# Sort levels with a mirrored first compare, denominators brought by transfers, and transposes set between the last expert outputs

## The chip, the cores and the metric

One core of one Trainium2 chip runs the whole program as one launch. The metric is the device time of the launch in microseconds. The kernel before took 3706.38 us (median of 3 runs, 3705.18 to 3707.63).

## The reference

A graph layer and then a mixture-of-experts layer, in float32, over 6250 nodes of 256 features and 200,000 edges:

```python
h = layernorm(x)
q, k, v = split((h @ W_qkv).reshape(nV, 8, 96), 3)            # 8 heads of 32
scores = sum(q[src] * k[dst], -1) / sqrt(32)
e = exp(scores - segment_max(scores, src)[src])
att = segment_sum(e / segment_sum(e, src)[src] * v[dst], src)  # by node, 256 wide
pre = layernorm(att @ W_o + h) * ln1_g + ln1_b
x1 = x + layernorm(gelu(pre @ W_i) @ W_out2 + pre) * ln2_g + ln2_b
xn = layernorm(x1)
gates = softmax(xn @ gW + gb); topw, topi = softmax(top_k(gates, 2))
out = x1 + shared_mlp(xn) + sum over topi of topw * expert_mlp(xn)   # 4 experts, 256-128-64-256
```

The sum of exponentials (the denominator) is kept apart: the attention leaves the unnormalised sums in `attT` [128, 2, nodes] and the denominators in `denT` [8 heads, nodes], and the dense part divides.

## The kernel before, in words

The program has three stages, one after the other, with a barrier between them.

**The sort** (`build_order`). 2^18 keys (an edge's source and target packed into a positive float) lie in `wide` as [128 partitions, 2048] and are sorted by a bitonic network on VectorE. `compare` (L191 to L195) is one layer: a minimum (L194) and a maximum (L195) from one buffer into the other. Levels k = 1 to 11 stay within a partition; level k has k layers of full width (two instructions of 128x1024 each). Directions are made by signs: between levels `scale_where_differ` (L200) multiplies the parts whose direction changes by -1 (L198), so that the compares themselves are always ascending. Levels k = 12 to 18 cross partitions: TensorE transposes the array (`order_turn_ps`, L333 and L341), ScalarE copies it out (L364), VectorE does the crossing layers on the transposed array (`ys`, k - 10 layers), it is transposed back, and VectorE does the layers within a partition (`xs`). All this is done in two halves: `y_done`, `x_done` and `landed` count halves, so that one half is transposed while the other is compared. In y every layer is done by halves (128x512), in x the first seven; the layer of x_bit(2) couples the halves and has full width. TensorE and ScalarE fill the time with the normalised input's projection to q, k and v.

**The attention** (`build_attention`) runs over 362 tiles of 128 rows of 5 edges; GpSimd gathers k and v rows by indirect transfers (L682). Nothing in it is changed.

**The dense part** (`build_dense`) runs over GR = 25 groups of N = 250 nodes, software pipelined: step g does the wide layers of group g, `project` of group g + 1 and the experts of group g - 1. The order on each engine is written out by hand in its `step` function, with semaphores between engines; steps 3 to 22 are a hardware loop of two steps a round. On TensorE a step is: `turn_xn(g-1)` (transposes of the normalised `xn` into `tr_ps`), `spread_sums(g+1)` (two matmuls of `denT` with `spreader` that repeat each head's denominator over its 32 rows, into `den_ps`, L1368), `turn_pre(g)` (transposes of `pre` into the same `tr_ps`), `gate_logits(g-1)`, `wide_layer(g)` (L1412), `project(g+1)` (L1380), `down_layer(g)` (L1424), `experts(g-1)` (L1450, L1468, L1474). ScalarE copies `tr_ps` to `xnT` (L1527) and `preT` (L1530) and does the activations. The wide layer and the experts' six pairs use two PSUM banks `mm_ps` in turn; `mm_free` waits until ScalarE is done with the one before last.

On VectorE a step is: `spread_out(g+1)` (maximum of the denominators with 0.5, L1252; reciprocal, L1254; product with `attT` into `attn`, L1256, which counts `normed`), the gates of g - 1, the first norm of g + 1, the second norm of g (L1272 makes `x1`, L1239 `xn`), the gate weights and `finish(g-1)` (L1320, L1324), which reads the expert outputs bank by bank behind the counts of `outs`. SP's queue has in step g: the wait for `x1` of g, the fetch of `h` and `x` for g + 2 (L1141, L1142), the wait for the results of g - 1 and their store (L1147).

A float32 matmul stands in the trace as two passes; L1412's x32 are 16 matmuls.

## Time and profile before

| | |
|---|---|
| Median of 3 runs | 3706.38 us |
| The profiled execution | 3705.84 us, its span 3704.1 us |
| Sort, to about | 478 us |
| Attention, to about | 2869 us |
| Dense part, 25 groups | to the end |
| VectorE, TensorE, ScalarE, GpSimd busy | 86%, 77%, 56%, 51% of the span |

The page of the profile gives the engines' busy time over the whole span; the three stages differ, so it has to be read by stretches. A row of the timeline has the start, the duration, the engine, line and operation, the tile written and the tiles read, and the count of instructions merged into it; in brackets the engine's idle time before it and what ended it.

### The profile page before, as it was taken

To read this page: it belongs to the slowest core of one execution; us is meant where nothing else is said; L and a number is where in the kernel's file an instruction comes from. 1 tells how busy PE (TensorE), PEld (TensorE's weight loads), DVE (VectorE), ACT (ScalarE), POOL (GpSimd) and SP (SyncE) were. 2 spreads that over 40 slices of the span, in tenths; PEclk is the share of its full clock that TensorE was granted. 3 is DMA by queue.
4 is the path that set the end of the run, shared out by engine and by line. 5 is a ranking of instruction groups with operands and counts; after the bars stand their busy time and mean duration, and the time that the engine had idled before them with its cause. 6 is when DMAs were issued, how large, how long until landed. Compare 5 with 4: busy or idle time off the path is not lost. (4 is left out here: it accounts for less than half of the span.)

```text
span 3704.1 us, 71622 instructions
## 1 busy us (share of the span) xinstructions
PE 2842.5 (77%) x15113; PEld 2244.1 (61%) x15113; DVE 3193.2 (86%) x6432; ACT 2085.1 (56%) x8578; POOL 1881.1 (51%) x1919
## 2 busy tenths in 40 slices
PE   0664447778788777777878777778777799999998
PEld 0553336566566555655656665556555688888887
DVE  9999979999999999999999999999998577777775
ACT  6332236666666666666666667666666133333333
POOL 1000057777777777777777777777776000000000
PEclk9876668988988898899898889998999799999999
DMA  2311156666666666666666666666665100000000
GB/s 97 112 68 52 42 167 196 195 196 196 196 196 195 195 196 195 196 196 195 196 196 196 195 195 197 196 195 196 195 197 172 41 25 24 23 25 23 23 23 17
DMA packets 315112, 521.54 MB, mean 141 GB/s; under 512 B 97970, under 2 KB 192291, under 8 KB 314935
## 3 DMA queue, kind: packets, MB, share of 16 engines
q0 software_dynamic: 144800, 409.84, 38.3%
q1 hardware_dynamic: 170262, 111.13, 10.5%
q8 instruction: 20, 0.33, 0.0%
q14 instruction: 30, 0.24, 0.0%
HBM read 551.96 MB, written 33.57 MB: 158 GB/s over the span
## 5 line engine op out<-in xcount | busy, mean ns | idle before, releaser
L682 POOL DMA_INDIRECT big<-kv_rows,att_idx x1810 | 1810.8, 1000 | 954.1 <-issue 543.8
L823 PE MATMUL att_sums_ps<-att_onehot,att_ev 128*128 128x128 f32 x7240 | 1138.9, 312 | 3.0 <-ACT denT L941 0.5
L823 PEld LDWEIGHTS att_sums_ps<-att_onehot,att_ev 128*128 128x128 f32 x7240 | 998.0, 216 | 44.0 <-issue 17.5
L910 ACT ACTIVATE att_ev<-big,att_e_act 128x32 f32<-128x32 f32 x2896 | 653.2, 307 | 43.8 <-PE att_sums_ps L826 28.3
L768 DVE TENSOR_TENSOR att_prod<-big,att_q_ps 128x1280 f32<-128x1280 f32 x362 | 537.1, 1484 | 117.6 <-DMA big<-kv_rows,att_idx 109.6
L774 DVE TENSOR_REDUCE att_raw<-att_prod 128x40 f32<-128x1280 f32 x362 | 537.9, 1486 | 0.0
L738 DVE TENSOR_TENSOR att_ev<-big,att_e_ps 128x512 f32<-128x512 f32 x724 | 487.9, 674 | 14.0 <-issue 12.1
L879 PE MATMUL att_max_ps<-ident,att_rowmax 128*16 128x128 f32 x362 | 105.1, 290 | 456.9 <-DVE att_rowmax L787 456.9
L1193 POOL TENSOR_TENSOR mlp_rstd<-mlp_var,mlp_minus_half 125x2 f32<-125x2 f32 x75 | 51.9, 692 | 746.8 <-DVE mlp_var L1236 746.8
L879 PEld LDWEIGHTS att_max_ps<-ident,att_rowmax 128*16 128x16 f32 x362 | 33.6, 93 | 584.4 <-issue 562.9
L844 PE MATMUL att_q_ps<-att_q,att_hotT 128*128 128x256 f32 x724 | 282.2, 475 | 4.1 <-DMA att_q<-q_rows 3.6
L969 ACT ACTIVATE att_fade<-att_half_mask,att_drop 16x2 f32<-16x2 f32 x362 | 106.6, 295 | 242.2 <-DVE att_drop L803 241.6
L939 ACT ACTIVATE attT<-attT,att_new_att,att_fadeT x724 | 234.7, 371 | 0.0
L797 DVE TENSOR_TENSOR_SCAN att_upto<-att_flags,att_upto,att_max_ps 16x128 f32<-16x128 f32 x362 | 169.2, 468 | 32.6 <-PE att_max_ps L879 31.8
L948 ACT ACTIVATE att_fadeT<-att_hot_ps 128x2 f32<-128x2 f32 x362 | 62.4, 172 | 237.1 <-PE att_hot_ps L853 237.1
L1412 PE MATMUL mlp_mm_ps<-mlp_preT,wide 128*128 128x250 f32 x800 | 188.0, 395 | 3.5 <-ACT mlp_preT L1530 0.7
L853 PE MATMUL att_hot_ps<-att_fade,att_half_spread 16*128 16x2 f32 x724 | 142.5, 264 | 60.0 <-ACT att_hotT L919 36.8
L194 DVE TENSOR_TENSOR wide<-wide 128x512 f32<-128x512 f32 (+1 forms) x197 | 175.3, 890 | 8.3 <-DVE wide L198 0.9
L844 PEld LDWEIGHTS att_q_ps<-att_q,att_hotT 128*128 128x128 f32 x724 | 121.5, 211 | 96.4 <-issue 89.8
L1424 PE MATMUL mlp_yb_ps<-wide,big 128*125 128x256 f32 x800 | 176.8, 379 | 0.8 <-ACT big L1537 0.8
L853 PEld LDWEIGHTS att_hot_ps<-att_fade,att_half_spread 16*128 16x128 f32 x724 | 127.7, 217 | 78.3 <-ACT att_fade L969 44.1
L195 DVE TENSOR_TENSOR wide<-wide 128x512 f32<-128x512 f32 (+1 forms) x197 | 174.1, 884 | 0.0
(196 smaller groups left out, 4738.9 us busy)
## 6 DMA issues: line engine op xcount, KB each, us to landing
att_q<-q_rows SPq DMA_DIRECT2D x362, 128.0 KB, 3.4
big<-kv_rows,att_idx POOLq DMA_INDIRECT x1810
kv_rows<-order_qkv SPq DMA_DIRECT2D x48, 256.0 KB, 2.0
big<-h_rows SPq DMA_DIRECT2D x25, 250.0 KB
big<-in_x_dram SPq DMA_DIRECT2D x25, 250.0 KB
out_dram<-mlp_res SPq DMA_DIRECT2D x25, 250.0 KB
big<-in_x_dram SPq DMA_DIRECT2D x6, 1024.0 KB
q_rows<-order_qkv SPq DMA_DIRECT2D x48, 128.0 KB, 1.7
```

Source lines behind the costliest of these rows:

```text
L194: nc.vector.tensor_tensor(b0, a0, a1, ALU.min)
L682: pool.indirect_dma_start(out=kv[b][:, j, :], out_offset=None, in_=K.kv_dram, in_offset=bass.IndirectOffsetOnAxis(ap=idx[:, u, j:j + 1], a ...
L738: nc.vector.tensor_tensor(ev[u % 2][:, slots].rearrange("p s (h c) -> p s h c", h=H), kv[b][:, slots, D:2 * D].rearrange("p s (h c) -> p s ...
L768: nc.vector.tensor_tensor(prod[:], kv[b][:, :, 0:D], q_ps[u % 2][:].unsqueeze(1).to_broadcast([P, SL, D]), ALU.mult).then_inc(multiplied, 1)
L774: nc.vector.tensor_reduce(raw[:].rearrange("p s h -> p (s h)"), prod[:].rearrange("p s (h c) -> p (s h) c", h=H), AX.X, ALU.add)\
L823: nc.tensor.matmul(att_ps[u % 2][:, k, :], ev[u % 2][:, j, k * P:(k + 1) * P], onehot[:, u, :], start=j == 0, stop=j == SL - 1)
L844: nc.tensor.matmul(q_ps[u % 2][:], hotT[:], q[u][:], start=True, stop=True).then_inc(expanded, 1)
L853: nc.tensor.matmul(fade_ps, half_spread[:], fade[:, b, :], start=True, stop=True).then_inc(spread, 1)
L910: last = nc.scalar.activation(ev[u % 2][:, j, h * S.HD:(h + 1) * S.HD], kv[b][:, j, D + h * S.HD:D + (h + 1) * S.HD], ACT.Copy, scale=e_ac ...
L939: nc.scalar.activation(K.attT[:, k, bass.ds(n0, 1)], K.attT[:, k, bass.ds(n0, 1)], ACT.Identity, bias=new_att[:, k:k + 1], scale=fadeT[:, ...
L1412: last = nc.tensor.matmul(mm_ps[m % 2][:, i, 0:N], w_i[:, k, c * P:(c + 1) * P], preT[:, k, :], start=k == 0, stop=k == 1)
L1424: last = nc.tensor.matmul(yb_ps[:, j, :], inter[:, c, j * TN:(j + 1) * TN], w_2[:, c, :], start=c == 0, stop=c == FC - 1)
```

## The change

In the sort, each level's first layer becomes `compare_mirrored`: it compares element i of a block of 2^k with element 2^k - 1 - i (the second operand is read, and the maximum is written, with negative steps). All blocks are then ascending, and the flips between levels go: `scale_where_differ` and the opening flip are taken out, and at level 10 one scaling of the whole row by a sign per partition stands in place of two half ones. In levels 12 to 18 the layers are done by halves only at the beginning and the end of a phase (`half_way`): in y the first two and the last three where there are more than five, in x the first three of eight; those between have full width.

In the dense part the denominators are written to DRAM once (`den_dram`, [8, 6250]), and for each group from 1 on SP fetches them back with each head's row repeated over 32 partitions (`fetch_sums`, two transfers a group, issued behind the fetch of `h` and `x`, and double buffered in `den`). `spread_sums` stays for group 0 alone. `turn_xn(g+1)` moves from the head of a step into the end of the experts before it, in front of the last three expert matmuls. The bank that `den_ps` had becomes a third `mm_ps` bank; `mm_free` waits one pair less, and the wait for `results` in the wide layer moves to its second pair.

```diff
...
+            def half_way(bufs, order, first, end, a):
+                for at in range(first, end):
+                    compare(bufs[at % 2], bufs[1 - at % 2], order[at], a * HALF, HALF)
...
-            def scale_where_differ(buf, one, other):
-                low, high = sorted((one, other))
-                v = buf[:].rearrange("p (a u b t c) -> p a u b t c", u=2, t=2, c=2 ** low, b=2 ** (high - low - 1))
-                scale(v[:, :, 0, :, 1, :], -1.0)
-                then(scale(v[:, :, 1, :, 0, :], -1.0))
+            def mirrored(buf, k):
+                if k < 3:
+                    v = buf[:].rearrange("p (a t c) -> p a t c", t=2, c=2 ** (k - 1))
+                    return v[:, :, 0, :], v[:, :, 1, ::-1]
+                if k == 3:
+                    v = buf[:].rearrange("p (t a c) -> p t a c", t=2, c=4)
+                    return v[:, 0], v[:, 1, :, ::-1]
+                v = buf[:].rearrange("p (h a t c) -> p h a t c", h=2, t=2, c=2 ** (k - 2))
+                return v[:, :, :, 0, :], v[:, ::-1, :, 1, ::-1]
+            def compare_mirrored(a, b, k):
+                a0, a1 = mirrored(a, k)
+                b0, b1 = mirrored(b, k)
+                nc.vector.tensor_tensor(b0, a0, a1, ALU.min)
+                then(nc.vector.tensor_tensor(b1, a0, a1, ALU.max))
...
-            odd, even = signs[:, 8:9], signs[:, 7:8]
+            odd = signs[:, 8:9]
...
-            then(scale(sides(xs[0], x_bit(1), 0, L)[0], -1.0))
...
-                for j in reversed(range(k)):
+                compare_mirrored(xs[now], xs[1 - now], k)
+                now = 1 - now
+                for j in reversed(range(k - 1)):
...
-                if k < FREE - 1:
-                    scale_where_differ(xs[now], x_bit(k), x_bit(k + 1))
-                elif k == FREE - 1:
-                    low, high = sides(xs[now], x_bit(k), 0, L)
-                    scale(low, even)
-                    then(scale(high, odd))
+                if k == FREE - 1:
+                    then(scale(xs[now][:], odd))
...
+                order = [y_bit(j) for j in reversed(range(FREE - 1, k))]
+                head, tail = (2, len(order) - 3) if len(order) > 5 else (len(order), len(order))
...
-                    now = 0
-                    for j in reversed(range(FREE - 1, k)):
-                        compare(ys[now], ys[1 - now], y_bit(j), a * HALF, HALF)
-                        now = 1 - now
+                    half_way(ys, order, 0, head, a)
+                    if head == len(order):
+                        dve.sem_inc(y_done, 1)
+                for at in range(head, tail):
+                    compare(ys[at % 2], ys[1 - at % 2], order[at], 0, L)
+                for a in range(2 if head < len(order) else 0):
+                    half_way(ys, order, tail, len(order), a)
...
+                order = [x_bit(j) for j in reversed(range(2, FREE - 1))]
...
-                    now = 0
-                    for j in reversed(range(3, FREE - 1)):
-                        compare(xs[now], xs[1 - now], x_bit(j), a * HALF, HALF)
-                        now = 1 - now
-                compare(xs[now], xs[1 - now], x_bit(2), 0, L)
-                now = 1 - now
+                    half_way(xs, order, 0, 3, a)
+                for at in range(3, len(order)):
+                    compare(xs[at % 2], xs[1 - at % 2], order[at], 0, L)
+                now = len(order) % 2
...
+        den = sb("den", [P, 2, 2, N], F32)
...
-        den_ps = pb("den_ps", [P, 2, N], F32)
...
-        mm_ps = [pb(f"mm_ps{i}", [P, 2, D], F32) for i in range(2)]
+        mm_ps = [pb(f"mm_ps{i}", [P, 2, D], F32) for i in range(3)]
+        den_ps = mm_ps[2][:, :, 0:N]
...
+        in_den = [sem("in_den0"), sem("in_den1")]
+        den_out = sem("den_out")
...
+        def wide_bank(m):
+            return mm_ps[(m + 2) % 3]
+        def expert_bank(m):
+            return mm_ps[m % 3]
...
-            one, two = (mm_ps, o_ps)[j]
+            one, two = (mm_ps[0:2], o_ps)[j]
...
+            def fetch_sums(g, b):
+                for k in range(2):
+                    heads = K.den_dram[k * (H // 2):(k + 1) * (H // 2), bass.ds(g * N, N)]
+                    sp.dma_start(den[:, b, k, :], heads.unsqueeze(1).to_broadcast([H // 2, S.HD, N]))\
+                      .then_inc(in_den[b], 16)
...
+            sp.dma_start(K.den_dram, K.denT[:, 0:S.V]).then_inc(den_out, 16)
...
+            sp.wait_ge(den_out, 16)
+            fetch_sums(1, 1)
...
+                    sp.wait_ge(normed, g + 1)
+                    sp.sem_inc(turns_pool, 1)
+                    fetch_sums(g + 2, b)
...
-            def spread_out(g):
-                dve.wait_ge(spread, g + 1)
-                if not is_int(g, 0):
+            def spread_out(g, b):
+                if is_int(g, 0):
+                    dve.wait_ge(spread, 1)
+                    sums = den_ps
+                else:
+                    dve.wait_ge(in_den[b], 16 * g + 16 * b)
...
-                nc.vector.tensor_single_scalar(rec[:], den_ps[:], 0.5, ALU.max).then_inc(rden, 1)
+                    sums = den[:, b]
+                nc.vector.tensor_single_scalar(rec[:], sums, 0.5, ALU.max).then_inc(rden, 1)
...
-            spread_out(0)
+            spread_out(0, 0)
...
-                    spread_out(g + 1)
+                    spread_out(g + 1, 1 - b)
...
-            def spread_sums(g):
-                if not is_int(g, 0):
-                    pe.wait_ge(normed, g)
+            def spread_sums():
...
-                                            K.denT[:, bass.ds(g * N, N)], start=True, stop=True)
+                                            K.denT[:, 0:N], start=True, stop=True)
...
-                    pe.wait_ge(acts, n - 1)
+                    pe.wait_ge(acts, n - 2)
...
-                if not (is_int(g, 0) or is_int(g, 1)):
-                    pe.wait_ge(results, NT * g - 2 * NT + 1)
...
-                    mm_free(at + m, is_int(g, 0) and m < 2)
+                    if m == 1 and not (is_int(g, 0) or is_int(g, 1)):
+                        pe.wait_ge(results, NT * g - 2 * NT + 1)
+                    mm_free(at + m, is_int(g, 0) and m < 3)
...
-                            last = nc.tensor.matmul(mm_ps[m % 2][:, i, 0:N], w_i[:, k, c * P:(c + 1) * P],
+                            last = nc.tensor.matmul(wide_bank(m)[:, i, 0:N], w_i[:, k, c * P:(c + 1) * P],
...
-                            last = nc.tensor.matmul(mm_ps[m % 2][0:w.shape[-1], i, 0:N], w, v,
+                            last = nc.tensor.matmul(expert_bank(m)[0:w.shape[-1], i, 0:N], w, v,
...
+                if not is_int(g, GR - 1):
+                    turn_xn(g + 1, 1 - b)
...
-            spread_sums(0)
+            spread_sums()
...
-                if back:
-                    turn_xn(g - 1, 1 - b)
-                if more:
-                    spread_sums(g + 1)
+                if is_int(g, 1):
+                    turn_xn(0, 0)
...
-                        nc.scalar.activation(inter[:, 2 * m:2 * m + 2, :], mm_ps[m % 2][:, :, 0:N], ACT.Gelu)\
+                        nc.scalar.activation(inter[:, 2 * m:2 * m + 2, :], wide_bank(m)[:, :, 0:N], ACT.Gelu)\
...
-                        last = nc.scalar.activation(h1[:, i, :], mm_ps[0][:, i, 0:N], ACT.Relu, bias=s_b1[:, i:i + 1])
+                        last = nc.scalar.activation(h1[:, i, :], expert_bank(0)[:, i, 0:N], ACT.Relu, bias=s_b1[:, i:i + 1])
...
-                            last = nc.scalar.activation(a1[:, e, :], mm_ps[m % 2][:, i, 0:N], ACT.Relu,
+                            last = nc.scalar.activation(a1[:, e, :], expert_bank(m)[:, i, 0:N], ACT.Relu,
...
-                    nc.scalar.activation(h2[:], mm_ps[1][:, 0, 0:N], ACT.Relu, bias=s_b2[:]).then_inc(acts, 1)
+                    nc.scalar.activation(h2[:], expert_bank(3)[:, 0, 0:N], ACT.Relu, bias=s_b2[:]).then_inc(acts, 1)
...
-                            last = nc.scalar.activation(a2[0:E2, e, :], mm_ps[m % 2][0:E2, i, 0:N], ACT.Relu,
+                            last = nc.scalar.activation(a2[0:E2, e, :], expert_bank(m)[0:E2, i, 0:N], ACT.Relu,
...
+    K.den_dram = nc.dram_tensor("den_rows", [S.H, S.V], F32).ap()
...
```

## Rows read from the trace of the kernel before

**Rows 1.** Busy time by stretch: us, each engine, granted clock, DMA share, GB/s.

```profile
11.00:472.00 461.00, 204.51 (x910) 172.96 (x910) 445.88 (x574) 186.77 (x451) 10.54 (x3) 0.76 0.20 69
480.00:2850.00 2370.00, 1831.08 (x10407) 1396.92 (x10407) 2159.85 (x4326) 1607.43 (x7535) 1811.78 (x1816) 0.89 0.69 196
2956.00:3646.00 690.00, 684.01 (x3236) 574.02 (x3236) 491.96 (x1292) 243.25 (x461) 45.64 (x66) 0.99 0.08 24
```

**Rows 2.** Costliest groups of the page: busy and mean ns, then idle before.

```profile
L682 POOL DMA_INDIRECT big<-kv_rows,att_idx x1810 | 1810.8, 1000 | 954.1 <-issue 543.8
```

**Rows 3.** Timeline of TensorE over one step: start us, duration us, instructions.

```profile
3303.97 7.02 PE L1412 MATMUL mlp_mm_ps<-mlp_preT,wide 128*128 128x250 f32 x32
...
3324.53 1.01 PE L1450 MATMUL mlp_mm_ps<-big,mlp_s_w 128*128 128x250 f32 x4
...
3325.61 1.91 PE L1450 MATMUL mlp_mm_ps<-big,mlp_e_w 128*64 128x250 f32 x8
...
3332.01 0.59 PE L1388 MATMUL mlp_tr_ps<-ident,mlp_xn 125*128 125x125 f32 x4
...
3332.53 1.11 PE L1368 MATMUL mlp_den_ps<-denT,spreader 8*128 x4
...
3333.57 0.65 PE L1388 MATMUL mlp_tr_ps<-ident,mlp_pre 125*128 125x125 f32 x4
...
3335.11 7.02 PE L1412 MATMUL mlp_mm_ps<-mlp_preT,wide 128*128 128x250 f32 x32
...
3341.97 1.89 PE L1380 MATMUL mlp_ya_ps<-big,mlp_attn 128*125 128x256 f32 x8
```

**Rows 4.** Groups by shape on VectorE, 0 to 480 us.

```profile
L198 DVE TENSOR_SCALAR wide<-wide 128x512 f32<-128x512 f32 x18 | 6.9, 424 | 0.3
```

**Rows 5.** Line L194: count, duration min/median/max in ns, first and last start.

```profile
L194 DVE TENSOR_TENSOR wide<-wide x197: 691/693/1228, 11.5 to 468.8; 128x512 f32<-128x512 f32 x124, 128x1024 f32<-128x1024 f32 x73
```

**Rows 6.** Timeline of VectorE and ScalarE around levels 16 and 17.

```profile
337.72 0.69 DVE L194 TENSOR_TENSOR order_y<-order_y 128x512 f32<-128x512 f32 x1
...
339.05 0.69 DVE L194 TENSOR_TENSOR order_y<-order_y 128x512 f32<-128x512 f32 x1
...
341.61 2.15 ACT L364 ACTIVATE wide<-order_turn_ps 128x512 f32<-128x512 f32 x2 [6.63 <-PE order_turn_ps L341]
...
367.19 1.23 DVE L194 TENSOR_TENSOR wide<-wide 128x1024 f32<-128x1024 f32 x1
...
369.58 0.69 DVE L194 TENSOR_TENSOR wide<-wide 128x512 f32<-128x512 f32 x1
...
378.69 0.60 ACT L364 ACTIVATE order_y<-order_turn_ps 128x512 f32<-128x512 f32 x1 [0.26 <-PE order_turn_ps L333]
...
379.36 0.69 DVE L194 TENSOR_TENSOR order_y<-order_y 128x512 f32<-128x512 f32 x1
```

**Rows 7.** Timeline of ScalarE in the same step as rows 3.

```profile
3324.73 0.83 ACT L1553 ACTIVATE big<-mlp_mm_ps,mlp_e_b 128x250 f32<-128x250 f32 x2 [0.86 <-PE mlp_mm_ps L1450]
...
3332.64 0.59 ACT L1527 ACTIVATE mlp_xnT<-mlp_tr_ps 128x500 f32<-128x500 f32 x1 [4.26 <-PE mlp_tr_ps L1388]
```

**Rows 8.** Timeline of VectorE in the same step.

```profile
3325.86 0.69 DVE L1272 TENSOR_TENSOR mlp_x<-mlp_z,big 125x512 f32<-125x512 f32 x1
...
3328.95 0.73 DVE L1239 TENSOR_SCALAR mlp_xn<-mlp_x,mlp_mv,mlp_rstd 125x256 f32<-125x256 f32 x2 [0.91 <-POOL mlp_rstd L1193]
...
3330.92 0.42 DVE L1320 TENSOR_TENSOR mlp_res<-mlp_mm_ps,mlp_x 125x256 f32<-125x256 f32 x1 [0.56 <-PE mlp_mm_ps L1474]
...
3335.92 0.67 DVE L1252 TENSOR_SCALAR mlp_rec<-mlp_den_ps 128x500 f32<-128x500 f32 x1
...
3340.05 0.68 DVE L1256 TENSOR_TENSOR mlp_attn<-attT,mlp_rec 128x500 f32<-128x500 f32 x1
```

**Rows 9.** Busy time by stretch, half microseconds of the same step; columns as rows 1.

```profile
3332.00:3332.50 0.50, 0.50 (x5) 0.36 (x3) 0.47 (x1) 0.00 (x0) 0.00 (x0) 1.00 0.34 123
3332.50:3333.00 0.50, 0.50 (x3) 0.45 (x3) 0.48 (x1) 0.36 (x1) 0.00 (x0) 1.00 0.18 61
```

## The prediction, made before the changed kernel was run

> **What bounds the kernel now.** I read the view by stretches first: busy time, granted clock and DMA for the sort, the attention and the dense part [rows 1]. In the sort (11 to 472 us) VectorE is busy 446 of 461 us and nothing else comes near: the sort is bound by VectorE's compares. In the attention (480 to 2850) GpSimd issues the gathers, and the page's costliest group says how: 1810 gathers of 1.00 us with 0.30 us of issue between them [rows 2], 2353 us together, which is the length of that stage. The change does not touch it, so it only moves in time. In the dense part TensorE is busy 684 of 690 us at full granted clock [rows 1]: one step lasts 3335.11 - 3303.97 = 31.14 us [rows 3], and TensorE's own stream is the bound. So a saving on VectorE counts in the sort, one on TensorE in the dense part, until the other engine's chain is late.
>
> **The sort.** Three edits.
>
> (1) The sign flips between levels go. The view by shape has 18 scalings of 128x512, 6.9 us busy with 0.3 idle: 7.2 us [rows 4]. The opening flip of one side goes too; it has 1024 elements, and I price it as one such pair, 0.8. At level 10 two flips become one over the whole row, which I take as nothing (some tenths at best). VectorE is alone on this path: 8.0 us saved.
>
> (2) Each level's first compare now reads and writes its second side backwards (22 instructions in 11 levels, as many elements as before). The trace has no backward access. From below: strides of one element and of a thousand, runs of one and of many, all give nearly one duration; the minimum and the median of the short form are 691 and 693 ns, and the longest of all forms is 1228 [rows 5]. From above: if a backward side halved the rate, each would cost about 1.2 us more, 22 x 1.2 = 26 us. I take zero, the end to which all measured forms point, and keep 26 for the range.
>
> (3) In the rounds across partitions half-width steps are joined. Two half steps start 339.05 - 337.72 = 1.33 us apart, 2.66 for both halves; a full one takes 369.58 - 367.19 = 2.39 [rows 6]: 0.27 saved for each joined step. Joined are 4 steps of each of the 7 x phases (of 7 that were halved, 3 stay), and 1, 2 and 3 in the y phases of k = 16, 17, 18: 34 x 0.27 = 9.2 us. The halves hid the transposes. What is left of the cover is two half steps in y: half 1's last landing in the y buffer ended at 378.69 + 0.60 = 379.29, and the third half step, in whose place half 1 would now start, began at 379.36 [rows 6]. That is just enough; I charge 0.1 us three times. In x three half steps stay, 3.99 us; the two copies into x take 2.15 [rows 6], and the first four transposes some 1.2 ahead of them. TensorE's projections, which fill the x phases, have slack there (205 of 461 us busy [rows 1]).
>
> Sort: 8.0 + 9.2 - 0.3 = 16.9 us. The bounds are 18 and, with (2) at its worst, -9.
>
> **The dense part, on TensorE.** Two things leave its stream. The four passes of the spread sums hold it from 3332.53 to 3333.57, 1.04 us [rows 3]. Taking them out alone would give little: the transposes of `pre` need `tr_ps`, which ScalarE empties at 3332.64 + 0.59 = 3333.23 [rows 7], so the sums were mostly hiding that wait (only 3333.57 - 3333.28 = 0.3 would be won). That is what the move of `turn_xn` is about: in front of the last six passes (6 x 0.216 = 1.30 us; 0.216 is 6.86/32 of the wide layer, 3335.11 to 3341.97 [rows 3]) it gives the copy its cover, because 1.30 exceeds the 0.11 + 0.59 that the copy needs. So the full 1.04 is saved. Its own four transposes cost the same 0.52 (3332.53 - 3332.01 [rows 3]) in the new place, and `xn` is there: it is done at 3328.95 + 0.73 = 3329.68 [rows 8], the new place comes at 3330.5 (the first output's end, 3330.7, less the 0.22 below).
>
> Second, the third `mm_ps` bank. The fifth expert pair starts at 3325.61, right behind the end of ScalarE's work on the third pair, 3324.73 + 0.83 = 3325.56 [rows 7], although the fourth pair of four passes had started at 3324.53 and was through at 3325.39 [rows 3]. With three banks it needs only the second pair: 0.22 saved. The sixth still has that wait but comes later. The wide layer runs at 0.216 a pass already and wins nothing. Together 1.26 us a step.
>
> **The dense part, on VectorE.** `attn` is ready at 3340.05 + 0.68 = 3340.73 [rows 8] and `project` starts at 3341.97 [rows 3]: slack 1.24, about what TensorE is to win. Three shifts: the expert outputs come 0.22 earlier, and VectorE's finish waits for them; the finish begins 0.2 us after the first output (3330.92 [rows 8]) and wants the second bank about 1.0 later, while the bank is now filled 0.52 + 0.86 + 0.2 = 1.58 after the first, so it stalls 1.58 - 1.2 = 0.37; and the maximum of the denominators, 0.67 us from PSUM [rows 8], reads SBUF. Bounds for that one: 0.67 (no change) and 0.42 (512 elements in SBUF, 424 ns [rows 4]); I take 0.42, the row of the same kind of instruction. Net 0.10 earlier, so slack 1.24 + 0.10 against 1.26: no stall, or 0.17 with the upper bound. I take 1.2 us a step.
>
> On this the Trainium skill (VectorE: DVE Perf Modes, section on the mode 2x_2P) has a reason: a one-source operation can use both read ports in SBUF, not in PSUM. By that rule the maximum gains the 0.25; without it the stall of 0.17 would make the step's gain 1.1 and the whole 2 us less.
>
> **The sums by transfer.** SP issues them behind `h` and `x`, once `x1` is done (3325.86 + 0.69 = 3326.55 [rows 8]); the added wait for `normed` is long met, and behind the two issues stands only the store, which waits for a later result. `h` and `x` stream at 123 GB/s until about 3332.75 [rows 9]. The sums are 2 x 128 rows of 1000 B, 256 KB. At 123 GB/s they take 2.1 us, end 3334.9, and some 0.3 to 0.8 until seen: 3335.2 to 3335.7; they are wanted at 3335.92 [rows 8] (+0.15 after the shifts above). So they just make it. Chain of this loop: `x1` to landing 9.0; to `attn` 4.6 (4.81 now, less 0.25); from `project`'s start to the next `x1` 15.7 now (3326.55 less 3341.97 - 31.14), of which I estimate 1.0 as VectorE's own queue, so 14.8 with the signalling: period = landing + 19.4. It overtakes TensorE's 29.9 when the landing is later than 10.5 us after `x1`.
>
> The Trainium skill (DMA: Bandwidth & Descriptors, section Rules for kernel authors) speaks against this edit: a transfer whose outermost dimension is below 16 runs on at most so many engines, and the source's is four heads. By that rule the rate is 4/5.4 of the one above (`h` and `x` hold a share of 0.34, 5.4 of 16 engines [rows 9]), 91 GB/s and 2.8 us: landing 0.7 later, at the edge of the slack, which is worth up to 0.2 us a step.
>
> At the start of the stage the table is stored, read back and only then the experts' weights are fetched; I take that as hidden, since group 1's sums and the weights are wanted later than they come; if not, it is one stall of a few us, which the range holds. In the last step the finish is 0.3 us later.
>
> **Sum.** Steps 2 to 23 in full, 1 and 24 in part: 23.5 x 1.2 = 28.2 us. With 16.9 and less 0.3: 44.8 us. The profiled execution took 3705.84 us (span 3704.1 and 1.7 around it); 3705.84 - 44.8 = 3661.0. The median of the three runs is 0.5 above the profiled one, so I forecast 3661. Own range: sort 15 to 18, step gain 0.95 to 1.35: 3656 to 3669.
>
> **Rivals.**
> A, the forecast, 3661: chance 0.69.
> B, the dense gain is mostly eaten: the sums land at half the rate (61 GB/s, 4.2 us, landing 11.2 us after `x1`, period 30.6), or the move of `turn_xn` finds `xn` not ready and only 0.3 + 0.22 a step is won. For: both margins are under 1 us and VectorE's slack is used up. Against: the rows put each on the good side. Gain 12 + 17: 3677. Chance 0.15.
> C, backward access costs: 26 us at the most, 3661 + 26 = 3687. For: no row shows it. Against: duration is blind to stride so far. Chance 0.07.
> D, slower than before: the transfer of the sums with its repeated source runs on one engine (123/5.4 = 23 GB/s, 11.1 us). Landing 18, period 37.4 instead of 31.14: 23 x 6.3 - 17 = +128, about 3834. The point from which it decides is a landing 12.5 us after `x1` (a period of 31.9, whose loss of 0.75 in 23 steps is the 17 us of the sort). For: it is the one operation of the change with a shape no row has. Against: 3.5 us are to spare. Chance 0.06.
> E, that little changes at all (sort gain lost and B together): 0.03, near 3700.
>
> Range for 8 in 10: A and nearly all of B, with the near part of C: 3653 to 3684. No change is what lies within 0.2%, 7.4 us, which is what a measurement of this kernel can tell. Faster 0.92 (A, B, C and part of E), same 0.02, slower 0.06.
>
> **What would show it.** Right: the first 22 backward compares at 1.22 us; no more 128x512 flips; the sort's end 17 us earlier; a step of 29.9 us with TensorE gapless; the gap before the fifth expert pair gone; `pre` transposed right behind the last expert output; VectorE's maximum at 0.42 us and not waiting for a DMA. Wrong: VectorE idle before that maximum, released by the DMA (B or D); TensorE idle before `project` (VectorE's chain is the bound) or before the moved transposes; backward compares over 1.3 us (C); new idle time of VectorE before half 1 in the rounds of k = 16 to 18.

## The result

The changed kernel takes 3655.66 us, the median of four runs from 3655.18 to 3658.13; the kernel before, in runs beside it, takes 3706.02, the median of four from 3705.18 to 3707.63. The ratio is 0.9864 (95% interval 0.9853 to 0.9876), 50.4 us less. The forecast was 3661.0 us, with a range of 3653 to 3684. The profiled execution of the changed kernel is the 3658.13 one, 2.5 above its siblings: its span is 3656.4 us, 47.7 below the 3704.1 of before, and the account below is made in these spans.

The view by stretches of the changed kernel answers to [rows 1]; the columns are length, busy time of TensorE, its weight loads, VectorE, ScalarE and GpSimd, then granted clock, DMA share and GB/s:

```profile
11.00:455.00 444.00, 202.09 (x910) 171.37 (x910) 429.98 (x485) 186.60 (x451) 10.05 (x3) 0.78 0.21 71
464.00:2833.00 2369.00, 1831.91 (x10407) 1396.51 (x10407) 2160.04 (x4326) 1606.71 (x7532) 1811.07 (x1816) 0.89 0.69 196
2938.00:3600.00 662.00, 656.25 (x3163) 553.28 (x3163) 489.64 (x1297) 244.05 (x462) 45.63 (x66) 1.00 0.10 33
```

VectorE's sort is some 16 us shorter, the attention keeps its length, and TensorE is still busy 99% of the dense part. Three marks show where the gain came: the first gather starts at 464.32 instead of 480.74 (16.4 us), the first wide layer at 2872.24 instead of 2888.61 (still 16.4), the last one at 3601.02 instead of 3649.37 (48.35), and behind it 0.65 is given back. So the dense part is worth 48.35 - 16.4 = 32.0 us.

**The sort.** The groups by shape of VectorE up to 466 us (count, then busy us and mean ns of one, then idle time before them and its releasers):

```profile
L196 DVE TENSOR_TENSOR order_y<-order_y 128x512 f32<-128x512 f32 x58 | 40.2, 693 | 5.9 <-ACT order_y L382 2.0 <-DVE order_y L197 0.8 <-DVE wide L204 0.2
...
L220 DVE TENSOR_TENSOR wide<-wide 128x1024 f32<-128x1024 f32 x11 | 13.5, 1226 | 0.4
L221 DVE TENSOR_TENSOR wide<-wide 128x1024 f32<-128x1024 f32 x11 | 13.4, 1218 | 0.0
```

L220 and L221 are the mirrored compares: 1226 and 1218 ns with one side read and written backwards, beside the 1228 that was the longest of the forward ones [rows 5]. The 128x512 scalings [rows 4] are gone. The 0.8 us in the first line, ended by VectorE's own compares, is the sum of three waits. The view names what ended a wait only from 0.15 us on, and waits of 0.147 us stand at such places in both kernels. Only one is longer than before, in level 17:

```profile
377.82 0.69 DVE L196 TENSOR_TENSOR order_y<-order_y 128x512 f32<-128x512 f32 x1 [0.50 <-DVE order_y L197]
```

So 0.35 us of waiting is new in the y phases, once, and none of it is for a transposed half.

**A step of the dense part.** TensorE in the changed kernel, start and duration in us, as [rows 3]:

```profile
3270.30 7.02 PE L1453 MATMUL mlp_mm_ps<-mlp_preT,wide 128*128 128x250 f32 x32
...
3291.25 1.01 PE L1491 MATMUL mlp_mm_ps<-big,mlp_s_w 128*128 128x250 f32 x4
3292.19 1.91 PE L1491 MATMUL mlp_mm_ps<-big,mlp_e_w 128*64 128x250 f32 x8
...
3297.29 0.59 PE L1429 MATMUL mlp_tr_ps<-ident,mlp_xn 125*128 125x125 f32 x4
3297.71 1.03 PE L1515 MATMUL mlp_mm_ps<-big 65*125 65x256 f32 x4
3298.58 0.59 PE L1515 MATMUL mlp_o_ps<-big 65*125 65x256 f32 x2
3299.01 0.59 PE L1429 MATMUL mlp_tr_ps<-ident,mlp_pre 125*128 125x125 f32 x4
...
3300.41 1.32 PE L1453 MATMUL mlp_mm_ps<-mlp_preT,wide 128*128 128x250 f32 x5
...
3307.61 1.55 PE L1421 MATMUL mlp_ya_ps<-big,mlp_attn 128*125 128x256 f32 x6 [0.18 <-DVE mlp_attn L1299]
```

This step lasts 3300.41 - 3270.30 = 30.11 us. The sums are out of the stream, the moved transposes are followed by the six passes that cover the copy, and `pre` is transposed right behind the last output. The fourth to fifth expert pair take 3292.19 - 3291.25 = 0.94 instead of 1.08: 0.14 won. At the end stands something new: `project` waits 0.18 us for VectorE's `attn`. The short matmuls around the copies have also come closer together: from one group's start to the next, `xn`'s transposes take 0.42 us (0.52 before), those of `pre` 0.43 (0.48) and the four-column products 0.97 (1.06), 0.24 in all. The same step on VectorE, as [rows 8]:

```profile
3292.28 0.69 DVE L1315 TENSOR_TENSOR mlp_x<-mlp_z,big 125x512 f32<-125x512 f32 x1
...
3297.49 0.42 DVE L1363 TENSOR_TENSOR mlp_res<-mlp_mm_ps,mlp_x 125x256 f32<-125x256 f32 x1 [0.71 <-PE mlp_mm_ps L1515]
...
3298.78 1.00 DVE L1367 SCALAR_TENSOR_TENSOR mlp_res<-mlp_mm_ps,mlp_wt,mlp_res 125x256 f32<-125x256 f32 x2 [0.35 <-PE mlp_mm_ps L1515]
...
3302.91 0.42 DVE L1295 TENSOR_SCALAR mlp_rec<-mlp_den 128x500 f32<-128x500 f32 x1
...
3306.79 0.68 DVE L1299 TENSOR_TENSOR mlp_attn<-attT,mlp_rec 128x500 f32<-128x500 f32 x1
```

The maximum takes 0.42 us from SBUF, where it took 0.67 from PSUM, and the wait for the second output bank is 0.35. The last packet of the copied sums ended at 3302.41, 0.50 us before the maximum began; between the end of its finish and the maximum VectorE was idle for 0.11.

**What the prediction did not know.** From wide layer to wide layer the kernel before takes 31.14 us in three steps out of four and 32.85 in the fourth, five times in the dense part. The stretches of one microsecond at the head of such a step (3271.12 to 3303.97), in the kernel before:

```profile
3272.00:3273.00 1.00, 1.00 (x4) 0.84 (x3) 0.97 (x3) 0.15 (x1) 0.00 (x0) 0.50 0.00 0
3273.00:3274.00 1.00, 1.00 (x4) 0.76 (x4) 1.00 (x1) 0.00 (x0) 0.00 (x0) 0.50 0.29 80
3274.00:3275.00 1.00, 1.00 (x4) 0.84 (x3) 1.00 (x1) 0.59 (x1) 0.00 (x0) 0.50 0.30 75
3275.00:3276.00 1.00, 1.00 (x6) 0.85 (x5) 0.91 (x1) 0.00 (x0) 0.00 (x0) 0.89 0.28 98
```

TensorE is busy all the time, but its granted clock is 0.50, the lower of its levels (1.2 GHz instead of 2.4), and the passes of the wide layer start 0.42 us apart instead of 0.21. It lasts 3.4 us and costs 1.7. The changed kernel has no such fall between its first steps and its last: the row of its dense part above has the clock at 1.00. That is 5 x 1.7 = 8.5 of the 32.0 us.

In spans: sort 16.4; first two dense steps 1.45; 22 steps at 31.12 without the falls against 30.12, 22.0; falls 8.5; end of the stage -0.65. Together 47.7.

The -0.65 is the clock's too. Behind the last wide layer, while TensorE is still at work, it is low for 3.4 us in the kernel before and for 6.8 us in this execution of the changed kernel. dense_only, an experiment below with the same dense part, has 3.4 us again. First the changed kernel, then dense_only, both some 34 us behind the start of the last wide layer; columns as above:

```profile
3635.00:3638.40 3.40, 3.40 (x9) 2.73 (x9) 0.94 (x6) 0.83 (x2) 0.00 (x0) 0.50 0.10 34
3649.40:3652.80 3.40, 3.40 (x18) 3.05 (x17) 0.49 (x3) 1.65 (x4) 0.00 (x0) 1.00 0.05 17
```

From that start to the end of the program it is 54.7 us before, 55.4 in this execution and 53.9 in dense_only. So the longer low stretch cost 1.5 us, and without it, as in dense_only, the end is 0.8 us shorter than before, not longer.

### The profile page after: what moved, and what is told of

It is laid out like the page before. It is cut to its first block and busy times, and to the rows that moved or that the text cites. A ratio compares the mean times of both kernels' runs of the same rounds, so it can differ in the third digit from the quotient of the medians.

```text
span 3656.4 us, 71520 instructions
## 1 busy us (share of the span) xinstructions
PE 2808.9 (77%) x15017; PEld 2218.8 (61%) x15017; DVE 3172.7 (87%) x6344; ACT 2084.8 (57%) x8578; POOL 1880.2 (51%) x1919
## 5 line engine op out<-in xcount | busy, mean ns | idle before, releaser
L1453 PE MATMUL mlp_mm_ps<-mlp_preT,wide 128*128 128x250 f32 x800 | 180.6, 384 | 1.6 <-ACT mlp_preT L1571 0.7
L1453 PEld LDWEIGHTS mlp_mm_ps<-mlp_preT,wide 128*128 128x128 f32 x800 | 153.2, 194 | 21.5 <-ACT mlp_preT L1571 1.1
L1465 PEld LDWEIGHTS mlp_yb_ps<-wide,big 128*125 128x125 f32 x800 | 150.1, 188 | 23.6 <-issue 1.1
```

The source lines that it names most:

```text
L1453: last = nc.tensor.matmul(wide_bank(m)[:, i, 0:N], w_i[:, k, c * P:(c + 1) * P], preT[:, k, :], start=k == 0, stop=k == 1)
L1465: last = nc.tensor.matmul(yb_ps[:, j, :], inter[:, c, j * TN:(j + 1) * TN], w_2[:, c, :], start=c == 0, stop=c == FC - 1)
```

## The experiments

Where a table or a sentence gives the "usual step", it is the distance between starts of the wide layers on TensorE's timeline. "Falls" are stretches of 3.4 us at a granted clock of 0.50 between the third wide layer and the last. Steps and falls are read from one profiled execution of each kernel; of the other executions only the time and the mean clock of the whole are on record.

### Each half of the change alone

```diff
 sort_only:  the kernel before, with build_order of the changed kernel
 dense_only: the changed kernel, with build_order of the kernel before
```

> The kernel before with the changed sort alone (mirrored levels, joined passes, no sign flips); attention and dense part are those of before. Additive theory: the sort gives the 16.4 us by which the first gather came earlier in the changed kernel (480.74 to 464.32), and nothing is given back behind it: 3689.5 us, and the dense part keeps its steps of 31.14 us with every fourth at 32.85. Rival, the sort's gain is partly lost at the attention's start (its loads come no earlier): 3694 or more. On the clock: if the low granted clock at the head of every fourth step belongs to the dense part's own work, the 0.50 windows stand at the same steps as before, shifted by 16.4 us; if it belongs to fixed moments of the run, they stand elsewhere in the steps or at other steps.

> The changed kernel with the sort of before: only the dense part is changed. Additive theory: 3706.0 - (50.4 - 16.4) = 3672 us, steps of 29.9 to 30.2 us with no step at 32.85 and no window at a granted clock of 0.50 between the second and the last step. Rival, the clock's fall in the kernel before depends on when the dense part begins: with the start at the old time some of the steps of about 1.7 us more come back, up to 8.5 us in all, 3680.

Measured: the sort alone 3690.71 us, ratio 0.9955 (0.9938 to 0.9971), 16.4 less than the 3707.08 beside it. The dense part alone 3671.36, ratio 0.9905 (0.9888 to 0.9921), 35.7 less. Together 52.1, beside 50.4 measured for both: the halves add up within what these runs can tell. The sort's gain passes through the attention whole.

The clock answered too. With the new sort and the old dense part the five falls are still there, 126 us apart, but not at the same steps, as the first theory had it: they come one step later, at 3036, 3162, 3288, 3415 and 3541 us instead of 3019 to 3524. With the old sort and the new dense part there are none. So they belong to the old dense part's work, and which step they strike depends on when it runs. The second rival of dense_only (falls that come back with the old start) is out.

### The moved transposes, taken back and done alone

```diff
 no_move (the changed kernel, the move undone):
                 expert_out(0, 0).then_inc(outs, 1)
-                if not is_int(g, GR - 1):
-                    turn_xn(g + 1, 1 - b)
...
-                if is_int(g, 1):
-                    turn_xn(0, 0)
+                if back:
+                    turn_xn(g - 1, 1 - b)
 move_only (the kernel before): the same two edits the other way round
```

> The changed kernel with the transposes of the second norm's rows back at the head of the step. The move's own price by the prediction was the 0.3 us of stall on the last step's end of the transposed rows, so 0.3 x 23 = 7 us more at most; by the trace of the changed kernel VectorE's chain (spread out, gates, norms, finish) holds the step at 30.11 against 29.9 of TensorE's work, so the stall hidden there is smaller, and 3 to 7 us more, 3659 to 3663. Theory of the light work (the granted clock falls because TensorE's short transposes, sums and four-column products stand together at the step's head): with the transposes back at the head, 2.0 us of light work against 1.4 in the changed kernel and 3.1 before, some windows at 0.50 come back, 1.7 us each, up to 8.5 us more, 3671. Theory of the step's length (31.14 us falls in with some regular moment, four steps apart): the step here is 30.2 to 30.4 us, no regular fall every fourth step.

> The kernel before with the transposes of the second norm's rows moved between the last expert outputs, and nothing else. In the changed kernel the move was worth 0.55 us a step (30.66 to 30.11), since without it TensorE waits 0.8 for the copy of the transposed rows; here the sums' matmuls (1.1 us) already fill that time, so 0 to 0.3 us a step: 3699 to 3707 with the falls of the clock kept. Theory of the light work: the head's short matmuls go from 3.1 to about 2.5 us and are still next to each other; if some amount between 2.0 (no fall with the transposes at the head in the changed kernel) and 3.1 decides, the 0.50 windows are gone here or at least fewer, 8.5 us less: 3691 to 3698. Theory of the step's length: steps of 30.9 no longer meet the same moment every fourth step; the falls come at other distances or not at all.

Measured: without the move 3671.92 us, ratio 0.9907 (0.9891 to 0.9924); the usual step is 30.66, 0.55 to 0.6 more than in the changed kernel, about twice what was expected (3659 to 3663 us). From the second wide layer to the last it takes 13 us more. The profiled execution took 3666.9 us, the other three 4.5 to 7 us longer; what they lost is not recorded. TensorE's timeline, without the move:

```profile
3333.18 0.59 PE L1429 MATMUL mlp_tr_ps<-ident,mlp_xn 125*128 125x125 f32 x4
3334.54 0.62 PE L1429 MATMUL mlp_tr_ps<-ident,mlp_pre 125*128 125x125 f32 x4 [0.77 <-ACT mlp_xnT L1566]
```

TensorE idles 0.77 us while ScalarE empties the PSUM tile. (VectorE waits here for the copied sums too, 7.9 us in 16 times between 3100 and 3600 us, but TensorE never waits for `attn` there, so this does not set the step.) The move alone, in the kernel before: 3707.36 us, ratio 1.0002 (0.9992 to 1.0011), usual step 31.15, five falls. So the removal of the sums and the move are worth little singly: before, the sums' passes (1.04 us) filled the time of that copy. Taken out without the move they leave 0.77 of it as a hole; moved without the removal, the transposes leave the sums where nothing waits. The prediction had this coupling and sized it alike (0.3 for the removal alone; here 31.15 - 30.66 = 0.49, third bank included).

For the clock: a head of the step with 2.0 us of transposes and four-column products (no_move) had no fall in the profiled execution, while a head of 2.5 us with the sums in it (move_only) kept all five. Neither theory named in the expectations (light work as such, and a coincidence of the step's length) was decided by this, and a third had come up: the sums' matmuls, which use 8 rows of the array.

### Where the clock's falls come from

```diff
 before_heavy (the kernel before: four more matmuls in each wide layer):
-                        for k in range(2):
+                        for k in range(4 if (m, i) in ((1, 0), (2, 0)) else 2):
 after_sums (the changed kernel, in turn_pre, ahead of turn):
+                for k in range(2):
+                    nc.tensor.matmul(tr_ps[:, k, :], K.spreader[:, k * P:(k + 1) * P], K.denT[:, bass.ds(g * N, N)],
+                                     start=True, stop=True)
 after_light (the changed kernel, in turn_pre, ahead of turn):
+                for again in range(3):
+                    for j in range(NT):
+                        for k in range(2):
+                            nc.tensor.transpose(tr_ps[:, k, j * TN:(j + 1) * TN], pre[:, b, j, k * P:(k + 1) * P], ...)
```

> The kernel before with four more full passes in each wide layer (two products made twice, the first one overwritten): 0.84 us more of TensorE's heavy work in each step and the same 3.1 us of light work at its head. Steps of 31.98. Theory of the light work: the granted clock still falls to 0.50 at the head of steps, for 3.4 us and a price of 1.7 us each time, though not necessarily every fourth. Theory of the step's length (31.14 meets some regular moment every fourth step): no falls between the second and the last step.

> The changed kernel with two matmuls over the eight rows of the sums (four passes, 1.1 us) put back at the head of every step, ahead of pre's transposes; their result is overwritten by these. Steps of 30.1 + 0.9 = 31.0. Theory of the eight rows: the granted clock fell in the kernel before because of the matmuls that use 8 of the 128 rows, as the move of the transposes alone left every fall in place (head of 2.5 us with the sums), while the head without sums (2.0 us of transposes and four-column products) had none: 0.50 windows come back at the heads of some steps, 3.4 us long and 1.7 us dear each. Theory of the total of light work: the head holds 2.5 us of it, as in the kernel with the moved transposes: falls too. Theory of the step's length alone: none, unless by chance. The next kernel tells the first two apart.

> The changed kernel with pre's four transposes made four times over at the head of every step (1.3 us more of short matmuls over all 128 rows by 125 columns) and no sums. Steps of 31.3. Theory of the eight rows: no fall of the granted clock between the second and the last step. Theory of the total of light work (2.7 us at the head, more than the 2.5 of the kernel with the moved transposes): falls at some heads, 1.7 us each.

Measured: 3764.64, 3684.19 and 3679.42 us, one run each. The price expected for before_heavy was wrong by two: four float32 matmuls are eight passes, 1.7 us, and its usual step is 32.84. The views of the whole dense part, one row for each kernel, columns as above. First before_heavy:

```profile
2930.00:3620.00 690.00, 684.89 (x3170) 575.57 (x3169) 452.15 (x1191) 225.57 (x426) 41.50 (x60) 0.96 0.07 22
```

Then after_sums, and below it two microseconds of one of its falls:

```profile
2930.00:3620.00 690.00, 687.55 (x3278) 575.30 (x3276) 493.90 (x1305) 246.92 (x469) 46.33 (x67) 0.99 0.10 33
...
3286.00:3287.00 1.00, 1.00 (x3) 0.77 (x3) 0.97 (x2) 0.00 (x0) 0.00 (x0) 0.50 0.14 35
3287.00:3288.00 1.00, 1.00 (x4) 0.82 (x3) 1.00 (x1) 0.59 (x1) 0.00 (x0) 0.50 0.31 77
```

And after_light:

```profile
2930.00:3620.00 690.00, 687.60 (x3469) 589.30 (x3468) 495.54 (x1315) 247.26 (x471) 46.33 (x67) 1.00 0.10 33
```

| kernel | sums' matmuls in each step | short work at the head, us | usual step, us | falls |
|---|---|---|---|---|
| before, sort_only | yes | 3.1 | 31.15 | 5 |
| move_only | yes | 2.5 | 31.15 | 5 |
| before_heavy | yes | 3.1 | 32.84 | 15 |
| after_sums | yes | 2.5 | 30.92 | 3 |
| after_light | no | 2.7 | 31.01 | 0 |
| no_move | no | 2.0 | 30.66 | 0 |
| changed, dense_only and the other five | no | 1.4 | 29.8 to 30.2 | 0 |

In the last line are the kernels of the parts below. The total of short work is out: after_light has more of it than after_sums and move_only and not one fall. Idle time is out as well: from 10 us ahead of a fall to its end TensorE is never idle for more than 0.15 us at a time, while no_move has a hole of 0.77 in its steps and no fall. The length of the step does not decide whether there are falls, but their number changes with it: the same head gave 5 at 31.15 us and 15 at 32.84. What parts the rows of the table is the four passes over 8 rows. That holds for the profiled executions of all fourteen kernels here. Why the clock answers to them is not seen in a trace. Against the transposes that took their place in after_light they differ in columns too (250 instead of 125), and other matmuls with few rows were not tried, so that it is the number of rows is argued and not shown. After_sums also had waits of VectorE for the sums' copy (4.9 us in 500), so its time is not the sums' price alone.

### The third bank

```diff
 two_banks (the changed kernel):
-                    pe.wait_ge(acts, n - 2)
+                    pe.wait_ge(acts, n - 1)
...
-            return mm_ps[(m + 2) % 3]
+            return mm_ps[m % 2]
...
-            return mm_ps[m % 3]
+            return mm_ps[m % 2]
```

(The wait for `results` goes back ahead of the wide layer's loop, as it stood before.)

> The changed kernel with two banks used in turn instead of three for the wide and expert products. The prediction took 0.22 us a step for the third bank, from the gaps between pairs 4 and 5: steps of 30.11 + 0.22 less what VectorE's chain hides (up to 0.2): 30.1 to 30.35, 0 to 5 us more, 3656 to 3661. Rival, the third bank does more than the prediction saw (the first wide product waits for the results of VectorE only at the second bank): 0.4 a step or more, over 3664.

Measured: 3664.02 us, ratio 0.9881 (0.9865 to 0.9898); the profiled execution took 3659.7, the lowest of its four. Its usual step is 30.1 to 30.3; over the 22 steps from the third wide layer to the last it is 30.24 on average, 0.11 more than with three banks. The pairs again, with two banks:

```profile
3292.71 1.01 PE L1491 MATMUL mlp_mm_ps<-big,mlp_s_w 128*128 128x250 f32 x4
3293.79 1.91 PE L1491 MATMUL mlp_mm_ps<-big,mlp_e_w 128*64 128x250 f32 x8
```

1.08 us apart, 0.14 more than with three. So in the trace the third bank is worth 0.11 us a step, 2.5 us in all, half of what was predicted. The other three runs of this kernel took some 4 us more than the profiled one, and the median is outside the expected 3656 to 3661 and at the rival's 3664. By the medians the bank is worth 8.4 us, and some 6 by the ratios to the kernel before (0.9881 against 0.9864), whose intervals overlap. What those runs lost is not recorded, so the rival is not out and the price of the bank stays open.

### Two chains at one limit

```diff
 finish_order (the changed kernel, VectorE):
-                    for o, e in ((one[:, 1, :], 0), (two[:, 0, :], 1), (two[:, 1, :], 2), (three, 3)):
+                    for o, e in ((one[:, 1, :], 0), (three, 3), (two[:, 0, :], 1), (two[:, 1, :], 2)):
 early_sums (the changed kernel, SyncE):
+                    sp.wait_ge(normed, g + 1)
+                    sp.sem_inc(turns_pool, 1)
+                    fetch_sums(g + 2, b)
                     fetch(g + 2, b, True)
-                    sp.wait_ge(normed, g + 1)
-                    sp.sem_inc(turns_pool, 1)
-                    fetch_sums(g + 2, b)
 both: the two edits together
```

> The changed kernel with VectorE's four weighted sums of a tile taken in the order expert 0, 3, 1, 2 instead of 0, 1, 2, 3: expert 3's rows are made first by TensorE, so they can fill the 0.35 us in which VectorE waits for experts 1 and 2 behind the moved transposes. Theory that VectorE's chain holds the changed step: each step 0.2 us shorter (0.35 of wait gone, but TensorE's own 29.9 us is then the bound), 30.11 to 29.9, 0.2 x 23 = 5 us less, 3651. Rival, TensorE holds the step already and the wait is slack: the steps stay at 30.1 and the time at 3656.

> The changed kernel with the copy of the sums alone issued at the head of SyncE's step. Its waits for the copied sums (1.2 us once, which made the step of 31.29, and 0.3 to 0.4 once or twice) are gone: 1.2 to 1.5 us less, 3654. VectorE's finish still waits 0.35 us for experts 1 and 2, so that steps stay at 30.0 to 30.1. Rival, the low rate of the copy (90 to 96 GB/s at a share of 0.26 to 0.28) holds up the loads or stores behind it on the queue: the waits move to h or x, 3656 or more.

> The changed kernel with VectorE's weighted sums in the order 0, 3, 1, 2 and with the copy of the sums issued at the head of SyncE's step, ahead of the fetch of h and x instead of behind it. Theory that two chains bound the changed step within 0.1 us of each other (VectorE's finish, with 0.35 us of waiting for experts 1 and 2; and the landing of the sums, which in the kernel with the new order alone ended 10 waits of 3.2 us in all between 3100 and 3600 us): with both taken away TensorE's 29.9 us or a little less is the step, the waits for the copied sums and TensorE's waits for attn are gone, 0.25 x 23 = 6 us less than the changed kernel: 3650. Rival, TensorE's own work with its gaps is 30.0 already: 3654 to 3656.

Measured: the new order alone 3656.81 us, ratio 0.9866 (0.985 to 0.9883), no gain where 5 us were expected; the early copy alone 3655.46, ratio 0.9859 (0.9844 to 0.9874), none that can be told, though the step of 31.29 is gone from its trace; both 3649.12, ratio 0.9845 (0.9831 to 0.9858), 57.6 less than the kernel before beside it. What VectorE waited for between 3100 and 3600 us says why (total us, times, longest). The changed kernel:

```profile
DVE mlp_res L1367 <- PE mlp_mm_ps L1515: 5.9, 17, 0.4
...
DVE mlp_rec L1295 <- DMA mlp_den<-den_rows: 0.3, 1, 0.3
```

With the new order alone:

```profile
DVE mlp_rec L1295 <- DMA mlp_den<-den_rows: 3.2, 10, 0.5
```

The 0.35 us at the second bank are gone, and in their place VectorE waits for the copied sums: it came to them earlier than they land. With the early copy alone that wait is gone and the 5.9 stays. With both, neither is left, and the steps are 29.75 and 29.88 in turn, TensorE's own stream without a wait for VectorE. Two chains, VectorE's finish and the landing of the sums, lay within about 0.1 us a step of each other, and each covered the other.

### How many engines carry the sums

```diff
 sums16 (finish_order, and in fetch_sums):
-                for k in range(2):
-                    heads = K.den_dram[k * (H // 2):(k + 1) * (H // 2), bass.ds(g * N, N)]
-                    sp.dma_start(den[:, b, k, :], heads.unsqueeze(1).to_broadcast([H // 2, S.HD, N]))\
+                for i in range(H):
+                    k, at = i // 4, i % 4 * S.HD
+                    sp.dma_start(den[at:at + S.HD, b, k, :],
+                                 K.den_dram[i:i + 1, bass.ds(g * N, N)].to_broadcast([S.HD, N]))\
```

> The changed kernel with VectorE's weighted sums in the order 0, 3, 1, 2 and the copy of the sums in eight transfers of one head each (outermost dimension 32 partitions) instead of two of four heads each (outermost 4), issued where the changed kernel issues them. Theory that the outermost dimension of 4 keeps the copy on 4 of the 16 engines (share 0.26 to 0.28 at 90 to 96 GB/s): the share in that stretch goes above 0.5 and the GB/s up with it, the copy lands 2 us earlier, the waits of VectorE for it (10 in 500 us with the new order alone) are gone, and the steps are those of the kernel with the early issue, 29.8: 3649 to 3650. Rival, the copy is bound by something else (reads of one row 32 times over, the transfers ahead of it, or the cost of six more issues on SyncE at some 0.04 to 0.6 us each): same rate or later landing, 3655 or more.

Measured: 3650.31 us, ratio 0.9845 (0.9829 to 0.9862). The changed kernel in two stretches of two microseconds, columns as [rows 9]:

```profile
3297.00:3299.00 2.00, 2.00 (x13) 1.69 (x12) 1.13 (x3) 0.59 (x1) 0.00 (x0) 1.00 0.34 121
3300.00:3302.00 2.00, 1.96 (x12) 1.73 (x12) 1.81 (x5) 1.51 (x2) 0.00 (x0) 1.00 0.27 93
```

(In the first it fetches `h` and `x`, in the second the copy of the sums runs alone.) With eight transfers of one head the sums run beside `h` and `x`, and then for half a microsecond alone:

```profile
3294.00:3295.00 1.00, 1.00 (x7) 0.89 (x6) 0.93 (x3) 0.59 (x1) 0.00 (x0) 1.00 0.49 169
3295.00:3296.00 1.00, 1.00 (x10) 0.90 (x9) 0.84 (x3) 0.04 (x1) 0.00 (x0) 1.00 0.56 180
3296.00:3296.50 0.50, 0.50 (x7) 0.50 (x6) 0.50 (x2) 0.50 (x1) 0.00 (x0) 1.00 0.33 104
```

The 169 and 180 GB/s at about 0.5 are the two streams together and not a faster copy. The packets can be told apart by their size in the trace, 1000 B for the sums and 1024 B for `h` and `x`. In the changed kernel the first packet of the sums starts at 3299.26, when those of `h` and `x` end, and the last ends at 3302.41: 3.15 us for 256 KB. With eight transfers they run from 3293.08 to 3296.83, 3.75 us, about as long as SyncE takes for the eight issues (3.86 us instead of 1.97). What has changed is that they no longer stand behind `h` and `x`, and that up to 13 of them are under way at one time instead of at most 6. So the traffic ends 7.1 us after the fetch's first issue instead of 9.2. VectorE's waits for the copy are gone, and the step is the 29.75 to 29.88 of the kernel with both edits.

So the landing can be brought forward in either way. The rivals had foreseen the same or a later landing and 3655 us or more, which did not come. But the theory's faster copy did not come either: that the shape of the two transfers kept them behind `h` and `x` fits these packets and is argued, and in the new form the issues are the likeliest limit.

The Trainium skill (DMA: Bandwidth & Descriptors, Rules for kernel authors) has the rule that an outermost dimension below 16 confines a transfer to at most that many engines. The trace agrees closely: with an outermost dimension of 4 the two transfers alone had a share of 0.27, 4.3 of 16 engines, at 93 GB/s.

## Why the prediction came out as it did

The direction, most of the mechanisms and the time's range held; the forecast was 5.3 us above the median, a little outside its own narrower range of 3656 to 3669. Under it lie errors of both signs, of 8.5 us on the one side and 5.6 on the other. That they nearly cancelled is luck, not working.

- **Backward access: zero, right.** 1226 and 1218 ns. The bound of 26 us and rival C fall.
- **The sort: 16.9 predicted, 16.4 measured.** The flips gave the 8.0 that was summed: level 12's first compare starts at 173.77 instead of 181.76. From there to the end of the sort 8.5 was won, where 9.2 less 0.3 was written. A joined step saved 0.26 in x instead of 0.27, and level 17 has the new wait of 0.35; no phase waits for a transposed half that it did not wait for before, so the cover for which 0.3 was charged cost nothing.
- **The sums and the move: right in mechanism.** No idle time before `pre`'s transposes, `xn` ready in time, and the two edits worth little one by one. The moved transposes take 0.42, not "the same 0.52". (6.86/32 is 0.214 and not 0.216, which changes nothing.)
- **The third bank: 0.22 predicted, 0.14 measured** at the pairs and 0.11 in the steps; by the medians it may be worth more, which stays open.
- **VectorE's slack: the step that failed on the losing side.** The prediction had slack 1.24 + 0.10 against a gain of 1.26 and wrote "no stall". Its two inputs were right (0.42 for the maximum, 0.35 against 0.37 for the second bank), but TensorE's own stream shrank by more, to 29.8 (31.15 less 29.82 is 1.33: 1.04 for the sums, 0.14 for the bank and the 0.24 of the short matmuls, less some 0.1 elsewhere), and the sums' landing lay at the same limit, with late ones now and then (1.2 us once, in a step of 31.29). `project` waits 0.18, and the usual step came to 30.0 to 30.1 instead of 29.9. With the first two steps, which won 1.45 together, and the end, which lost 0.65, that makes 22.8 us where 28.2 less 0.3 was written. Of these 5.1, 1.5 are the low clock at the end.
- **The landing: its time nearly right, what follows from it wrong.** The sums alone ran at 93 GB/s, near the 91 worked out by the Trainium skill's rule (DMA: Bandwidth & Descriptors, Rules for kernel authors) and not the 123 of the main sum. The last packet ended 9.4 us after `x1` (3292.28 + 0.69), and in the steps in which VectorE waited for it in finish_order the maximum began about 0.5 later. No row of before had shown that last piece; the 0.3 to 0.8 written for it held. So the landing was 9.9 us after `x1`, and the prediction had 9.0, or 9.7 with that rule. Its chain gave a period of landing + 19.4, which is 29.3 and no limit. From `x1` of the step shown above the same chain is 9.9 to the start of the maximum, 4.6 to `attn`, 0.1 to `project`'s start and 15.3 to the next `x1` (3322.94), together 30.0. The term that failed is the 1.0 us taken off as VectorE's own queue: most of it is still there, 15.5 from `attn` on where 14.8 was written. Rival B's "half the rate" and rival D's single engine fall, but B's other half, that the landing sets the step, is true as soon as VectorE is 0.35 us quicker.
- **The start of the stage: right that it is hidden.** VectorE waits 4.5 us once for the first copied sums, at 2906.21, and the first two steps are 1.45 us shorter than before all the same; with both edits that wait is gone and they take 66.2 us instead of 66.1.
- **The clock: not in the prediction at all.** It took one step of 31.14 as every step and read 684 of 690 us busy as "full granted clock". The row itself had 0.99 [rows 1], and 0.01 of 690 us is 6.9 us of missing clock. The term that was left out is 8.5 us, and it is why the time came out below the forecast and not above it: 44.8 - 0.5 (sort) - 5.1 (dense steps and end) + 8.5 = 47.7.

Without the missed term the parts as measured are 39.2 us, and the changed kernel's time would have been some 3667.

## What to carry to other kernels

Take the length of a step over many steps, not over one: a distance of 31.51 on average beside a typical 31.14 is a cost with an owner. A mean granted clock of 0.99 is worth opening stretch by stretch. When an edit that removes a wait brings nothing, look at what the same engine waits for next in that very kernel: here two chains stood at one limit, and only both edits gave the 6.5 us.

## What the chip showed that was not expected

- TensorE's granted clock fell to 0.50 for 3.4 us at a time while the engine was never idle for more than 0.15 us at a time, in all five kernels with matmuls over 8 rows at the head of each step and in none of the nine without them, in one profiled execution of each. The falls cost 1.7 us each, 8.5 in the kernel before and, by that price, 15 x 1.7 = 25.5 in before_heavy.
- Making the heavy part of the step longer gave more falls, not fewer (15 against 5).
- The same dense part ended with 3.4 us of low clock in one execution and 6.8 in another, a difference of 1.5 us in the time.
- A compare over 1024 elements with one side backwards takes the time of a forward one, 1218 to 1226 ns.
- Eight small transfers landed sooner than two large ones of the same bytes, 7.1 against 9.2 us behind the fetch's first issue, although their issues took SyncE twice as long and their own packets took 3.75 us instead of 3.15: they ran beside the transfers issued ahead of them instead of behind.
